# Expert outputs weighted in place in PSUM, and the first expert work moved into attention's drain

### Which function is being tuned?

```python
gating = jax.nn.softmax(X @ Wg + bg, axis=-1)
top_k_indices = jnp.argsort(gating, axis=-1)[..., -TOPK:]
h1 = jnp.einsum('bsd,edh->bseh', X, W1) + b1
h3 = jnp.einsum('bsd,edh->bseh', X, W3) + b3
h = jax.nn.silu(h1 * h3)
expert_outputs = jnp.einsum('bseh,eho->bseo', h, W2) + b2
topk_out = jnp.take_along_axis(expert_outputs, top_k_indices[..., None], axis=2)
topk_w = jnp.take_along_axis(gating, top_k_indices, axis=-1)
mixed = jnp.sum(topk_w[..., None] * topk_out, axis=2)
return mixed @ Wf + bf
```

### What does the change do?

- `weigh` writes the product into the PSUM bank it reads, and `accumulate` adds from there; a down bank is freed by the accumulation (for expert 0 by the product, as before).
- In the ranking of batch 1's gates, one operand of the comparisons and of the mask product lies in PSUM, and the two counts are reduced apart instead of added first.
- In the drain the scores use four half banks instead of two, the up products of the first two expert units run there, batch 0's gates are transposed, stored and their weights' loads issued there, and ScalarE loads the Silu table there. VectorE, no longer GpSimd, makes the low halves of W3 and W1, ahead of the ranking.
- In the expert block several shared steps move by one unit, and the additions of the final bias from unit 16 to unit 40.

```diff
+        DRAIN = 16 * (UNITS - 2) + 2 * (NT - LAG)
+        UP_AT, GATE_T_AT = {4: 0, 7: 1}, 3
+        def score_bank(g):
+            if g < DRAIN or (g - DRAIN) % 4 < 2:
+                return tps[g % 2][:]
+            c = (g - DRAIN) % 4 - 2
+            return nat[1][:, c * QH:(c + 1) * QH]
...
-        GATE_AT = {(H + 12, 6): (0,), (H + 14, 4): (1,), (UNITS, 4): (2, 3), (UNITS, 5): (4, 5), (UNITS, 7): (6, 7)}
+        GATE_AT = {(H + 12, 6): (0,), (H + 14, 4): (1,), (UNITS, 6): (2, 3, 4), (UNITS, 7): (5, 6), (UNITS + 1, 1): (7,)}
...
+            sp.wait_ge(keep["gwTc"], 1)
+            sp.dma_start(scr["gates"][0], keep["gwT0"][:]).then_inc(keep["g_out"], 16)
+            sp.wait_ge(keep["g_out"], 16)
+            sp.wait_ge(pv_done, 4 * (UNITS - 1) + 2)
+            gate_weights(sp, scr, keep, 0, keep["g_first0"], keep["g_rest0"])
...
-                        w3, w1, w3_hi, w1_hi, w3_lo, w1_lo = up_weights(keep)
-                        pool.wait_ge(near_done, NT * (UNITS - 1))
-                        pool.wait_ge(nat_done, NT * (UNITS - 1))
-                        for n, (w, hi, lo) in enumerate(((w3, w3_hi, w3_lo), (w1, w1_hi, w1_lo))):
-                            pool.wait_ge(keep["w_hi_done"], n + 1)
-                            nc.gpsimd.tensor_tensor(lo, w, hi, ALU.subtract).then_inc(keep["w_lo_done"], 1)
...
+            def up_products(n):
...
+                x_h, x_l = x_hi[:, 0:4, :], x_lo[:, 0:4, :]
+                for half, w_h, w_l in ((0, w3_hi, w3_lo), (1, w1_hi, w1_lo)):
+                    o, cols = nat[n][:, half * QH:(half + 1) * QH], slice(n * P, (n + 1) * P)
+                    nc.tensor.matmul(o, w_h[:, 0, cols], x_h, start=True, stop=False)
+                    nc.tensor.matmul(o, w_l[:, 0, cols], x_h, start=False, stop=False)
+                    nc.tensor.matmul(o, w_h[:, 0, cols], x_l, start=False, stop=True).then_inc(keep["up"], 1)
...
+                    if s == UNITS and t in (4, 5):
+                        w, hi, lo = up_weights(keep)[t - 4::2]
+                        v.wait_ge(nat_done, NT * (UNITS - 1))
+                        v.wait_ge(keep["w_hi_done"], t - 3)
+                        nc.vector.tensor_tensor(lo, w, hi, ALU.subtract).then_inc(keep["w_lo_done"], 1)
...
+        def weighed(k):
+            g, at = k // (NE + 1), k % (NE + 1)
+            return NE * g + at + 1 - (at > 5)
         def freed(k):
-            g, e, _ = entries[k]
-            at = k - (NE + 1) * g
-            if e == NE:
-                return added, NE * g + at
-            return mixed, NE * g + at + 1 - (at > 5)
+            return (mixed, weighed(k)) if entries[k][1] == 0 else (added, adds(k))
...
-        CONTEXT_AT = {1: 2, 2: 3}
-        PROJECT_AT = {3: 2, 5: 3}
-        RESIDUAL_AT = {4: 2, 6: 3}
+        CONTEXT_AT = {2: 2, 3: 3}
+        PROJECT_AT = {4: 2, 6: 3}
+        RESIDUAL_AT = {5: 2, 7: 3}
...
-        LOW_M, BIAS_M = {11: 2, 14: 3}, 16
+        LOW_M, BIAS_M = {12: 2, 15: 3}, 40
...
                 v.wait_ge(g_first[half] if e < 2 else g_rest[half], 16 * use)
-                if k >= 2 and adds(k - 2):
-                    v.wait_ge(added, adds(k - 2))
-                dst = acc[:, g, :] if e == 0 else gated[k % 2][:]
-                nc.vector.tensor_tensor(dst, ps[DOWN[k % 2]][:], weight[:, NE * half + e, :], ALU.mult).then_inc(mixed, 1)
+                o = ps[DOWN[k % 2]][:]
+                dst = acc[:, g, :] if e == 0 else o
+                nc.vector.tensor_tensor(dst, o, weight[:, NE * half + e, :], ALU.mult).then_inc(mixed, 1)
...
-                    v.wait_ge(*freed(k))
-                part = ps[DOWN[k % 2]] if e == NE else gated[k % 2]
-                nc.vector.tensor_tensor(acc[:, g, :], part[:], acc[:, g, :], ALU.add).then_inc(added, 1)
+                    v.wait_ge(mixed, weighed(k))
+                nc.vector.tensor_tensor(acc[:, g, :], ps[DOWN[k % 2]][:], acc[:, g, :], ALU.add).then_inc(added, 1)
```

More of the change, by code:

```diff
@@ L73, in store_parts, with score_halves @@
         queue.dma_start(dst, parts[which][:, part, b * T:(b + 1) * T]).then_inc(keep["parts_stored"][b], 16)
+def score_halves(keep):
+    return [n[:, c * QH:(c + 1) * QH] for n in keep["nat"] for c in range(2)]
 def prologue(nc, a, scr, keep):
@@ L108, in prologue @@
         hmask = sb("hmask", [P, H])
-        ps = [ctx.enter_context(nc.psum_tensor(f"pp{i}", [P, QH], F32)) for i in range(8)]
+        ps = score_halves(keep) + [ctx.enter_context(nc.psum_tensor(f"pp{i}", [P, QH], F32)) for i in range(4)]
         x_in, w_in, b_in, brow_in = sem("x_in"), sem("w_in"), sem("b_in"), sem("brow_in")
@@ L462, in gate_part @@
     logit, gate, gmax = t["logit"][:, tiles, :], t["gate"][:, tiles, :], t["gmax"][:, tiles]
+    first = t.get("gate_b", gate)
     fl = lambda x: x[:].rearrange("p t e f -> p t (e f)")
     mine = gate.unsqueeze(3).to_broadcast([P, NT, NE, NE])
-    other = gate.unsqueeze(2).to_broadcast([P, NT, NE, NE])
+    other = first.unsqueeze(2).to_broadcast([P, NT, NE, NE])
     if part == 0:
@@ L472, in gate_part @@
         step(nc.vector.tensor_tensor(gate, gate, gmax.unsqueeze(2).to_broadcast([P, NT, NE]), ALU.mult))
+        if "gate_b" in t:
+            step(nc.vector.tensor_copy(t["gate_b"], gate))
+            step(nc.vector.tensor_copy(t["later_b"].rearrange("p (e f) -> p e f", e=NE), t["later"][:]))
     if part == 2:
@@ L477, in gate_part @@
     if part == 4:
-        lat = t["later"][:].rearrange("p e f -> p (e f)").unsqueeze(1).to_broadcast([P, NT, NE * NE])
-        step(nc.vector.tensor_tensor(fl(t["ties"]), fl(t["ties"]), lat, ALU.mult))
+        lat = t.get("later_b", t["later"][:].rearrange("p e f -> p (e f)")).unsqueeze(1).to_broadcast([P, NT, NE * NE])
+        step(nc.vector.tensor_tensor(fl(t["ties"]), lat, fl(t["ties"]), ALU.mult))
     if part == 5:
-        step(nc.vector.tensor_tensor(fl(t["beats"]), fl(t["beats"]), fl(t["ties"]), ALU.add))
+        step(nc.vector.tensor_reduce(t["rank"][:], t["ties"][:], AX_X, ALU.add))
     if part == 6:
-        step(nc.vector.tensor_reduce(t["rank"][:], t["beats"][:], AX_X, ALU.add))
+        step(nc.vector.tensor_reduce(t["rank_b"], t["beats"][:], AX_X, ALU.add))
     if part == 7:
-        rank = t["rank"][:]
+        rank = t["rank_b"]
+        step(nc.vector.tensor_tensor(rank, rank, t["rank"][:], ALU.add))
         step(nc.vector.tensor_scalar(rank, rank, 1.5, None, ALU.is_lt))
-        nc.vector.tensor_tensor(t["gwx"][:, b].rearrange("p e t -> p t e"), gate, rank, ALU.mult).then_inc(done, 1)
+        nc.vector.tensor_tensor(t["gwx"][:, b].rearrange("p e t -> p t e"), rank, gate, ALU.mult).then_inc(done, 1)
 def up_weights(keep):
@@ L521, in attention @@
         gates["beats"], gates["ties"] = pairs[:, 0], pairs[:, 1]
+        gates["rank_b"] = sb("rank_b", [P, NT, NE])[:]
         nw = sb("nw", [P, 3, NT])
@@ L534, in attention @@
         crec = sb("crec", [P, NT])
-        nat = [ctx.enter_context(nc.psum_tensor(f"nat{i}", [P, T], F32)) for i in range(2)]
+        warm = sb("warm_silu", [P, 1])
+        nat = keep["nat"]
         tps = [ctx.enter_context(nc.psum_tensor(f"tps{i}", [P, QH], F32)) for i in range(2)]
@@ L859, in transposed @@
                 g = 16 * u + n
-                if g >= 2:
+                if g >= DRAIN + 4:
+                    pe.wait_ge(exp_done, g - 3)
+                elif g >= DRAIN + 2:
+                    pe.wait_ge(near_done, NT * UNITS)
+                    pe.wait_ge(far_done, NT * UNITS)
+                elif g >= 2:
                     pe.wait_ge(exp_done, g - 1)
@@ L869, in transposed @@
                     pe.wait_ge(sub_act, (NT - ON_DVE) * u + min(NT, kt + 2) - ON_DVE)
-                o, q, k = tps[n % 2], qst[u % 4], kst[u % 4]
+                o, q, k = score_bank(g), qst[u % 4], kst[u % 4]
                 G = near[u % 2]
@@ L888, in transposed @@
                 last.then_inc(t_done, 1)
+            w3_hi, w1_hi, w3_lo, w1_lo = up_weights(keep)[2:6]
+            def up_products(n):
+                if n == 0:
+                    pe.wait_ge(near_done, NT * UNITS)
+                    pe.wait_ge(far_done, NT * UNITS)
+                    pe.wait_ge(keep["lo0_done"], 2)
+                    pe.wait_ge(keep["w_hi_done"], 2)
+                    pe.wait_ge(keep["w_lo_done"], 2)
+                else:
+                    pe.wait_ge(exp_done, 16 * UNITS)
+                x_h, x_l = x_hi[:, 0:4, :], x_lo[:, 0:4, :]
[4 more added lines that the diff above has]
+                    nc.tensor.matmul(o, w_h[:, 0, cols], x_l, start=False, stop=True).then_inc(keep["up"], 1)
             for s in slots():
@@ L923, in _ @@
                             last.then_inc(pv_done, 1)
+                    if s == UNITS + 1 and t == GATE_T_AT:
+                        pe.wait_ge(fin_done, UNITS - 1)
+                        pe.wait_ge(keep["gw0_done"], 1)
+                        nc.tensor.transpose(misc[0:NT * NE, 0:P], keep["gwx"][:, 0].rearrange("p e t -> p (e t)"), ident[:])\
```

(81 more changed lines are left out.)

### What did one profiled run look like?

The page is one execution under the profiler, slowest core; times in us unless marked ns, Lnnn a source line. Parts: engine busy times, 40 slices in busy tenths (PEclk is TensorE's granted clock), DMA queues, the critical chain, the costliest instruction groups (busy, mean ns, idle before and its releaser), DMA issues. The chain is left out here.

```text
span 772.6 us, 17265 instructions
## 1 busy us (share of the span) xinstructions
PE 704.9 (91%) x5398; PEld 472.9 (61%) x5398; DVE 606.5 (78%) x1527; ACT 534.8 (69%) x972; POOL 489.4 (63%) x752
## 2 busy tenths in 40 slices
PE   5418499999999999999999999999999799999995
PEld 4216366666666666666666666666563578778783
DVE  4754698888888888888898998878889565877666
ACT  4621277777777777777777777777777678867665
POOL 8555585577656776587665689666616357756564
PEclk9859899999999999999999999999999999999999
DMA  7568878787777877887767787777850430033001
GB/s 197 116 200 236 268 217 249 231 260 218 222 229 236 255 222 219 239 260 216 223 203 234 233 241 209 218 224 204 252 143 1 141 134 1 1 112 109 2 0 55
DMA packets 171976, 139.67 MB, mean 181 GB/s; under 512 B 13360, under 2 KB 158320, under 8 KB 171888
## 3 DMA queue, kind: packets, MB, share of 16 engines
q1 hardware_dynamic: 170192, 135.54, 59.7%
q0 software_dynamic: 1120, 2.90, 1.5%
q10 hardware_dynamic: 576, 0.13, 0.1%
HBM read 97.38 MB, written 40.89 MB: 179 GB/s over the span
## 5 line engine op out<-in xcount | busy, mean ns | idle before, releaser
L1011 ACT ACTIVATE probs<-tps 128x512 f32<-128x512 f32 x512 | 278.4, 597 | 118.2 <-PE tps L884 97.1
L1112 DVE TENSOR_REDUCE st<-nat 128x1 f32<-128x640 f32 (+1 forms) x256 | 218.0, 852 | 0.0
L1108 DVE CUSTOM_DVE_ANT_0 near<-nat,skew 128x384 f32<-128x384 f32 (+1 forms) x256 | 133.0, 519 | 78.9 <-PE nat L849 50.4
L801 POOL TENSOR_SCALAR fix<-cmask,raw 128x128 f32<-128x128 f32 x248 | 88.5, 378 | 153.8 <-ACT raw L1033 153.8
L836 PE MATMUL nat<-kst,qst 126*128 126x192 bf16 (+7 forms) x1056 | 155.4, 270 | 10.5 <-DMA pskew<-skew_ring 7.5
L805 POOL TENSOR_TENSOR raw<-raw,fix 128x1024 f32<-128x1024 f32 x62 | 146.8, 2368 | 5.2
L877 PE MATMUL tps<-qst,kst 128*128 128x512 bf16 (+3 forms) x512 | 141.7, 306 | 1.8 <-ACT probs L1011 1.0
L921 PE MATMUL pv<-probs,vst 128*32 128x512 f32 x1024 | 136.4, 605 | 0.8 <-ACT probs L1011 0.8
L884 PE MATMUL tps<-ident,near 128*128 128x128 f32 x704 | 129.9, 274 | 0.0
L1354 POOL TENSOR_TENSOR h_lo<-hf,h_hi 128x512 fp32r<-128x512 f32 x62 | 86.4, 1412 | 58.7 <-ACT hf L1541 58.7
L836 PEld LDWEIGHTS nat<-kst,qst 126*128 126x128 bf16 x1056 | 79.3, 97 | 61.8 <-issue 31.2
(11 more groups left out here) (251 smaller groups left out, 1074.0 us busy)
## 6 DMA issues: line engine op xcount, KB each, us to landing
skew_ring<-raw SPq DMA_DIRECT2D x64, 512.0 KB, 4.0
skew<-skew_ring SPq DMA_DIRECT2D x32, 1024.0 KB, 6.3
pskew<-skew_ring SPq DMA_DIRECT2D x64, 512.0 KB, 6.4
probs<-gates_by_expert SPq DMA_DIRECT2D x4, 1536.0 KB, 9.1
kst<-kparts SPq DMA_DIRECT2D x32, 96.0 KB
skew_ring<-zeros SPq DMA_DIRECT2D x1, 2048.0 KB
kst<-kparts SPq DMA_DIRECT2D x32, 64.0 KB
raw<-in_L_ffn_W SPq DMA_DIRECT2D x2, 1024.0 KB, 10.5
```

What stands on the lines that cost most here:

```text
L801: last = nc.gpsimd.tensor_scalar(fix[:, t, :], mask[:], r[:, kind, t, col:col + 1], 0.0, ALU.mult, ALU.add)
L1011: nc.scalar.activation(probs[:, n, :], tps[n % 2][:], ACT.Exp, scale=SCALE).then_inc(exp_done, 1)
L1108: nc.vector.tensor_tensor_reduce(out=near[u % 2][:, t, x0:x1], in0=nat[t % 2][:, 0:hi - lo], in1=skew[u % 2][:, t, x0:x1], scale=1.0, scal ...
L1112: nc.vector.reduce_max(st[:, t, 1:2], nat[t % 2][:, hi - lo:T], AX_X).then_inc(far_done, 1)
```

### How fast was the old version?

| what | before |
|---|---|
| time, median of 3 runs | 772.55 us |
| time of the profiled execution | 774.44 us |
| its span | 772.6 us |
| PE busy | 704.9 us (91%) |
| DVE busy | 606.5 us (78%) |
| ACT busy | 534.8 us (69%) |
| POOL busy | 489.4 us (63%) |
| drain of attention | about 581.6 to 605.0 us |
| expert block | 605.3 us to the end |
| W2, two halves, issued from 605.30 | 4.9 us from issue to landing |
| gate weights of a group, 2 MB, first issued at 611.36 | 7.0 and 12.3 us to landing |

### What did the forecast say?

The prediction took TensorE to set the expert stage's time. Stalls of +4.9 and +0.9 us, less 1.4 us for the gates' stage and 1.0 us for start and drain, made +3.4 us: 776.0 us, range 772.8 to 779.0.

### What happened to the run time?

The kernel now needs 1.2% more time.

The changed kernel took 783.08 us (median of 4 runs, 780.36 to 783.64) beside 772.66 us for the kernel before (4 runs): ratio 1.0123, 95% interval 1.0094 to 1.0152. Timed once more on another occasion it took 781.02 us (4 runs) beside 773.21 us (13 runs): 1.0108, interval 1.0083 to 1.0132. It is slower by some 8 to 10 us.

The account below looks back on a forecast made before the run.

Parts of the forecast that it names:

- its sign: Whole kernel: predicted slower, chance 0.62, against 0.26 for within 0.3% and 0.12 for faster.
- its first cause: Expert stage: expert 4's PSUM bank comes free only after VectorE's accumulation, so TensorE waits 1.6 us before expert 5.
- Each group has a new wait of 1.6 us ahead of expert 5's down product, which nothing catches up.: Expert stage: TensorE waits 1.6 us for expert 4's accumulation; the gate product waits for TensorE's unit, so nothing recovers it.
- The waits add 4.9 us in three groups and 0.9 us in the last, 5.8 us.: Expert stage: stalls before expert 5 add 4.9 us over three groups; the last, running into the closing chain, 0.9 us.
- The faster accumulation is off TensorE's path.: Expert stage: VectorE's accumulation, 861 ns before the change, gets faster but lies off TensorE's path.
- Start and drain together give 1.0 us.: Expert start and attention's drain: early products take 2.8 us out, partly lengthening the drain; with W2's wait, net -1.0 us.
- The wait of 1.87 us on the residual: Start and drain: this wait of 1.87 us was to shrink, counted within their joint -1.0 us.
- W2 now queued behind 2 MB: Expert start: VectorE already waits 1.28 us for W2, which now queues behind 2 MB of gate weights; no separate term.
- The gates' stage gives back 1.4 us.: Gates' stage: one 1.40 us wait on GpSimd goes through moved bias additions and lighter port use, -1.4 us.
- The forecast of 776.0 us, at most 779.0.: Whole kernel: +3.4 us in sum, giving 776.0 us, range 772.8 to 779.0.

### Why was the prediction right in its sign and its first cause, and wrong in its size?

The kernel became slower for two reasons, each shown by undoing it. Writing the weighted expert outputs back into PSUM makes the bank of expert 4 come free only after an accumulation that VectorE runs behind the gate product of the same unit: with the products put back into SBUF the kernel took 777.8 us in place of 783.1 (781.0 when timed again), and with that part alone in the kernel before it took 778.5 us in place of 772.9. And W2, which the second gate product waits for, is loaded behind 2 MB of gate weights issued early in attention's drain: with that load put behind W2 it took 776.7 us. With both undone it took 772.7 us, the time of the kernel before.

Point by point:

- *Each group has a new wait of 1.6 us ahead of expert 5's down product, which nothing catches up.* Right in the mechanism: the traces show 1.50 us in three groups and 1.16 us in the first. Letting VectorE accumulate expert 4 ahead of the gate product, with the products still in PSUM, took the kernel to 777.8 us, so it is the late release that costs, and not the use of PSUM. In the first group about half was caught up, as the wait ahead of expert 6 shrank from 1.24 to 0.70 us.
- *The waits add 4.9 us in three groups and 0.9 us in the last, 5.8 us.* Somewhat too large: with the products put back into SBUF the expert stage of the changed kernel was 4.8 us shorter, 0.9 us from the first group, 1.8 from the second and the third, 0.5 from the last (three times 1.6 is 4.8, not 4.9). With the in-place product alone in the kernel before, the stage was 5.8 us longer; the agreement is luck, since that holds 4.6 us lost in the first group, with a wait of 2.77 us and a low clock behind it, and 2.8 us won elsewhere.
- *The faster accumulation is off TensorE's path.* Right for the changed kernel: the accumulation fell from 861 to 682 ns at the mean and VectorE was busy for 11 us less, with no gain in time. In the kernel before it was not quite so: with the in-place product alone, TensorE's wait of 1.30 us for the gates of batch 1 went, and the stretch from unit 20 to unit 30 took 22.6 us in place of 24.2.
- *Start and drain together give 1.0 us.* This is the step that failed. The drain gave 0.9 us (from the row of maxima sent off in the last but one slot to the start of the block, 21.88 us before and 20.97 us after, two units' products included; all eight profiles have one of these two times within 0.02 us). But the start cost more than that: W2's lateness put 3.6 us onto TensorE's path, and at unit 13 the changed kernel was 2.3 us behind, in spite of the two units done early. Together start and drain cost 1.4 us. The wait of 1.87 us on the residual went, as foreseen. The prediction saw that W2 now queued behind 2 MB, and put no more than part of it into the sum; by its own numbers, 2 MB in flight until after W2's issue, the cast had to start some microseconds later. Measured, W2's first half landed 7.87 us after its issue in place of 4.28 us, the 3.6 us that the stage lost. The two units done in advance could not help, since the second gate product stands behind the cast of W2 on VectorE.
- *The gates' stage gives back 1.4 us.* This failed too. The wait of 1.40 us on GpSimd was replaced by two of 0.47 and 0.73 us, and the wait of 1.30 us for the gates went. But new waits came with the moved steps: with both causes undone TensorE waits 1.25 and 0.70 us for VectorE ahead of expert 6 in the first two groups, and 0.7 us more for GpSimd at unit 13. From unit 18 to unit 34 that kernel took 40.65 us in place of 40.93, but from unit 13 to unit 35, which holds the moved steps whole, 58.3 us in place of 57.0. So 1.3 us were lost where 1.4 us were to be won.
- *The forecast of 776.0 us, at most 779.0.* With what was measured in place of the terms, 4.8 us of stalls, 1.4 us for start and drain and 1.3 us for the moved steps make 7.5 us, or about 780 us. The medians of 781.0 and 783.1 us lie above this by the scatter ahead of the expert block and by the clock in its first units; how much each gave was not measured.

What became of the units done early: with both causes undone, unit 7 starts 15.05 us after the block's start in place of 16.41 us, 1.4 us earlier. At unit 14 the lead is 0.3 us: TensorE waits 0.51 and 0.73 us for GpSimd's low halves at unit 13, where it had waited 0.53 us once. By unit 63 it is nothing (149.92 against 149.88 us). Which of the shared steps moved by one unit makes GpSimd late there, and which makes expert 6 wait, was not tried.

### What carries over to other kernels?

A buffer that is saved by working in place is paid for by its release: look for the one use where the next writer comes a step sooner than in the rest, here the extra bias entry between experts 4 and 5, and where the reader that frees the buffer stands in its engine's program. A load that is issued earlier pushes back all later ones of its queue, so before moving one forward, find which of the transfers behind it is waited for first. And compare stages, not only totals, when the part ahead of the stage scatters by more than the effect.

### What did the runs show of the hardware?

TensorE's clock fell after it had stood still for W2. In the second profile of the changed kernel it waited 5.51 us; then this table by stretches (busy us of PE, PEld, DVE, ACT, POOL, granted clock, DMA share, GB/s) has:

```profile
612.00:616.50 4.50, 4.50 (x15) 3.92 (x16) 4.19 (x5) 4.50 (x6) 1.34 (x2) 0.50 0.96 330
616.50:620.00 3.50, 3.50 (x14) 2.79 (x14) 2.89 (x4) 1.69 (x3) 2.47 (x2) 0.79 0.11 39
```

The granted clock was 0.50, that is 1.2 of 2.4 GHz, and the matmuls of 512 columns started 0.43 us apart in place of 0.23 until 617.67. Unit 6 began 17.58 us after the block's start. In the first profile, after a wait of 5.19 us, they were 0.43 us apart only until 617.22 and unit 6 began after 16.41 us. Of the 1.2 us between them 0.3 are the longer wait, so the clock added 0.9 us more in one profile than in the other. In the first it added nothing that lasted: beside the kernel whose gate weights are loaded behind W2 it was 3.6 us late both when the wait ended and at unit 6. Where the wait was 1.61 us (gate weights behind W2), the clock read 1.00 in both stretches of 10 us around it. A shorter wait could lower it as well: with the in-place product alone it read 0.50 behind the wait of 2.77 us. The Trainium skill, "TensorE: Matmul & The Clock Gate", section "HAM oscillation — how this bites in real kernels", tells of a kernel whose TensorE starts cold after each wait for a transfer; the traces here agree, 0.50 after 5.51 us.

W2's delay is the queue's. The Trainium skill, "DMA: Bandwidth & Descriptors", section "Two DMAs through the same engine are not ordered", says that the descriptors of one queue of one DMA engine start in order. The traces agree: 7.87 us from issue to landing behind the weights, 4.28 us ahead of them. By the trace's records of single packets, W2's first packet starts 3.8 us after the issue in the changed kernel, when over 900 of the 1024 packets of the weights ahead of it have started, and 1.0 us after it before the change.

GpSimd holds VectorE up. In the drain before the change, this part of VectorE's timeline ranks the gates while GpSimd subtracts:

```profile
586.82 0.68 DVE L474 TENSOR_TENSOR fix<-gate 128x512 f32<-128x512 f32 x1
587.54 4.93 DVE L476 TENSOR_TENSOR fix<-gate 128x512 f32<-128x512 f32 x1
592.50 4.92 DVE L479 TENSOR_TENSOR fix<-fix,later 128x512 f32<-128x512 f32 x1
```

GpSimd's two subtractions ran from 585.94 to 591.92 and from 591.88 to 596.86 us; the two long instructions of VectorE end 0.6 us behind each. With the subtractions on VectorE, 2.28 us each, the same comparison in the changed kernel takes 0.69 us:

```profile
589.83 2.28 DVE L1214 TENSOR_TENSOR pskew<-raw,rawqk 128x2048 fp32r<-128x2048 f32 x1
...
593.61 0.69 DVE L485 TENSOR_TENSOR fix<-gate 128x512 f32<-128x512 f32 x1
594.34 0.69 DVE L488 TENSOR_TENSOR fix<-later,fix 128x512 f32<-128x512 f32 x1
```

Taking work from GpSimd thus made VectorE finish the ranking sooner in spite of 4.6 us more to do: 11.9 us from its first cast to the gates (585.36 to 597.28) in place of 15.6 us (584.55 to 600.12). The Trainium skill, "SBUF — State Buffer", section "Who interferes with whom", says that the two engines share a pair of ports by an exclusive lock that is held for a whole instruction. These rows agree with it, as do the accumulation's 861 ns with two operands in SBUF against 682 ns with one in PSUM.
